# Self attention: row maxima of two heads at once on row groups, and score tiles of one key tile per bank

### What is the reference?

```python
# x: 4096 tokens, 128 features, taken as one sequence; 4 heads of d = 32, 4 experts
sx = einsum('bsh,ndh->bnsd', x, hl_w) + hl_b
q = einsum('bnsd,neod->bneso', sx, wq)      # a query per head and expert
k = einsum('bnsd,nod->bnso', sx, wk)        # a key per head
v = einsum('bnsd,nod->bnso', sx, wv)
scores = einsum('bnesd,bntd->bnest', q, k) * d ** 0.5 + causal
att = softmax(scores, axis=-1)
qkv = einsum('bnest,bntd->bnesd', att, v)
...
```

### What does the change do?

The maxima of the heads 2n and 2n + 1 with the same expert are computed together. Their scores come from the high parts alone (32 rows a head, straight from the tiles of the projections), with each head on its own group of rows of TensorE; a maximum is over 1024 keys in two banks. The order of the turns becomes expert by expert, with the heads inside. The maxima of a pair of turns are placed among the units of the two turns ahead of it, and those of the first two turns stand ahead of everything. The tile of scores holds one key tile in one bank instead of two in two, and the exponential is taken per key tile.

```diff
-    RING_SHARE = 0.92
+    PAIR_SHARE = 1.94
...
-            pm = k.ps(ctx, "sa_pm", [P, 2, CW])
-            pt = k.ps(ctx, "sa_pt", [P, 2, 2, OWN])
+            pm = k.ps(ctx, "sa_pm", [P, 2, GROUP])
+            pt = k.ps(ctx, "sa_pt", [P, 2, OWN])
...
-            KB = [(t, w) for t in range(OT_N) for w in range(2 * (t + 1))]
-            RING = len(KB) + 1
+            KB = [(t, w) for t in range(OT_N) for w in range(t + 1)]
+            USES = 2 * len(KB) + 1
...
-                    plan += [(j, "scores", g, j), (j + 1.0, "low", g, j), (j + LAG + 0.3, "values", g, j), (j + LAG_LOW + 0.35, "values_low", g, j)]
+                    plan += [(j, "scores", g, (j, 0)), (j + 0.5, "scores", g, (j, 1)), (j + 1.0, "low", g, j), (j + LAG + 0.3, "values", g, j), (j + LAG_LOW + 0.35, "values_low", g, j)]
...
-            plan = [(-1, "ring", 0, i) for i in range(RING)]
+            plan = [(-2, what, 0, i) for i in range(len(KB)) for what in ("pair", "max_a", "max_b")] + [(-1, "row", 0, 0)]
+            for p in range(1, G // 2):
+                for i in range(len(KB) + 1):
+                    at = (p - 1) * 2 * PJ + place((i + 0.5) / (len(KB) + 1) * PAIR_SHARE)
+                    if i < len(KB):
+                        plan += [(at, "pair", p, i), (at + 0.3, "max_a", p, i), (at + 0.9, "max_b", p, i)]
+                    else:
+                        plan += [(at, "row", p, 0)]
...
+            def data(g):
+
+                e, h = divmod(g, H)
+                return h, h * E + e
...
-                            mm = nc.tensor.matmul(pm[:, u % 2], QS[0:MR, g, t * P:(t + 1) * P], KS[0:MR, g // E, w * CW:(w + 1) * CW],
-                                                  start=True, stop=True)
+                    def pair(p, i):
+
+                        u = p * USES + 2 * i
+                        if u >= 1:
+                            pe.wait_ge(reduced, u)
+                        t, w = KB[i]
+                        for part in range(2):
+                            keys = slice((2 * w + part) * CW, (2 * w + part + 1) * CW)
+                            for x in range(2):
+                                e, h = divmod(2 * p + x, H)
+                                rows = slice(h * DH, (h + 1) * DH)
+                                mm = nc.tensor.matmul(pm[:, (u + x) % 2, part * CW:(part + 1) * CW], qhi[rows, e, t * P:(t + 1) * P], khi[rows, keys],
+                                                      start=True, stop=True)
+                                if part == 1:
+                                    mm.then_inc(scored, 1)
...
+                        if v >= 2:
+                            pe.wait_ge(probs, v - 1)
+                        if j == 0 and i == 0 and g % 2 == 0:
+                            pe.wait_ge(reduced, (g // 2 + 1) * USES)
+                        nc.tensor.matmul(pt[:, v % 2, o:OWN], KS[0:KR, h, (2 * j + i) * P:(2 * j + i + 1) * P],
+                                         QS[0:KR, d, o:OWN], start=True, stop=False, skip_group_check=True)
+                        nc.tensor.matmul(pt[:, v % 2, o:o + (i + 1) * QSTEP], k.identb[:], causTb[:, (1 - i) * QSTEP:2 * QSTEP], start=False, stop=True,
+                                         skip_group_check=True).then_inc(trans, 1)
...
-                            nc.scalar.activation(Pr[:, u % PSL, :, o:OWN], pt[:, u % 2, :, o:OWN], ACT.Exp).then_inc(probs, 1)
+                            for i in range(2):
+                                v = 2 * u + i
+                                act.wait_ge(trans, v + 1)
+                                nc.scalar.activation(Pr[:, u % PSL, i, o:OWN], pt[:, v % 2, o:OWN], ACT.Exp).then_inc(probs, 1)
...
+                    def maximum(p, i, x):
+
+                        u = p * USES + 2 * i + x
+                        t, w = KB[i]
+                        m = mx[:, p % 2, x, t, w:w + 1]
                         dve.wait_ge(scored, u + 1)
...
+                        if w < t:
                             dve.tensor_reduce(m, pm[:, u % 2], AX.X, ALU.max).then_inc(reduced, 1)
```

More of the change, by code:

```diff
@@ L1440, in stage_self_attention @@
         causAb = k.sb(outer, "sa_causAb", [P, GROUP], BF16)
+        khi = k.sb(outer, "sa_khi", [P, N], F16)
+        qhi = k.sb(outer, "sa_qhi", [P, E, OWN], F16)
         causTb = k.sb(outer, "sa_causTb", [P, 2 * QSTEP], BF16)
@@ L1476, in stage_self_attention @@
             ones_row = k.sb(ctx, "sa_ones_row", [1, CW], F16)
-            khi = k.sb(ctx, "sa_khi", [P, N], F16)
             klo = k.sb(ctx, "sa_klo", [P, N], F16)
-            qhi = k.sb(ctx, "sa_qhi", [P, E, OWN], F16)
             qlo = k.sb(ctx, "sa_qlo", [P, E, OWN], F16)
@@ L1623, in stage_self_attention @@
             Pl = k.sb(ctx, "sa_probs_lo", [P, PSL, 2, OWN], F16)
[L1624 to L1627, removed]
+            mx = k.sb(ctx, "sa_mx", [P, 2, 2, OT_N, OT_N], F32)
+            junk = k.sb(ctx, "sa_junk", [P, 2, GROUP], BF16)
+            mc = k.sb(ctx, "sa_mc", [P, 2, 2, OT_N], F32)
+            mh = k.sb(ctx, "sa_mh", [P, 2, 2, OT_N], F16)
             rd = k.sb(ctx, "sa_rd", [P, OT_N], F32)
@@ L1651, in low @@
                 o = first_query(u % PJ)
-                eng.wait_ge(probs, u + 1)
+                eng.wait_ge(probs, 2 * (u + 1))
                 eng.tensor_tensor(Pl[:, u % PSL, :, o:OWN], Pr[:, u % PSL, :, o:OWN], high(u, o), ALU.subtract).then_inc(done, 1)
@@ L1669, in turn_plan, with place @@
                 for j in range(PJ):
-                    plan += [(j, "scores", g, j), (j + 1.0, "low", g, j), (j + LAG + 0.3, "values", g, j), (j + LAG_LOW + 0.35, "values_low", g, j)]
+                    plan += [(j, "scores", g, (j, 0)), (j + 0.5, "scores", g, (j, 1)), (j + 1.0, "low", g, j), (j + LAG + 0.3, "values", g, j), (j + LAG_LOW + 0.35, "values_low", g, j)]
                 end = PJ - 1 + LAG_LOW + 0.35
                 plan += [(end + 0.1, "sums_out", g, 0), (end + 1.6, "by_token", g, 0), (end + 1.7, "results", g, 0)]
-                if g + 1 < G:
-                    plan += [(at_share((i + 0.5) / RING * RING_SHARE), "ring", g + 1, i) for i in range(RING)]
                 return [(at + g * PJ, *rest) for at, *rest in plan]
-            plan = [(-1, "ring", 0, i) for i in range(RING)]
+            def place(share):
+                turn = int(share)
+                return turn * PJ + at_share(share - turn)
+            plan = [(-2, what, 0, i) for i in range(len(KB)) for what in ("pair", "max_a", "max_b")] + [(-1, "row", 0, 0)]
[6 more added lines that the diff above has]
+                        plan += [(at, "row", p, 0)]
             for g in range(G):
@@ L1702, in use_ring, with row @@
+                    def row(p):
+                        u = p * USES + USES - 1
+                        pe.wait_ge(reduced, u - 1)
+                        pe.wait_ge(mcol, 3 * (p + 1))
+                        for x in range(2):
                             for t in range(OT_N):
-                                mm = nc.tensor.matmul(pm[0:1, u % 2, t * P:(t + 1) * P], mh[:, g % 2, t:t + 1], ident16[:],
+                                mm = nc.tensor.matmul(pm[0:1, u % 2, x * CW + t * P:x * CW + (t + 1) * P], mh[:, p % 2, x, t:t + 1], ident16[:],
@@ L1704, in use_ring, with scores @@
                                                       start=(t == 0), stop=True, skip_group_check=True)
-                        else:
-                            t, w = KB[i]
-                            mm = nc.tensor.matmul(pm[:, u % 2], QS[0:MR, g, t * P:(t + 1) * P], KS[0:MR, g // E, w * CW:(w + 1) * CW],
-                                                  start=True, stop=True)
                         mm.then_inc(scored, 1)
-                    def scores(g, j):
-                        u = g * PJ + j
+                    def scores(g, j, i):
+                        v = 2 * (g * PJ + j) + i
+                        h, d = data(g)
@@ L1714, in scores @@
                         o = first_query(j)
[L1715 to L1721, removed]
@@ L1722, in scores @@
-                        nc.tensor.matmul(pt[:, u % 2, 0, o:o + QSTEP], k.identb[:], causTb[:, QSTEP:2 * QSTEP], start=False, stop=True,
-                                         skip_group_check=True)
-                        nc.tensor.matmul(pt[:, u % 2, 1, o:o + 2 * QSTEP], k.identb[:], causTb[:], start=False, stop=True,
+                        if v >= 2:
+                            pe.wait_ge(probs, v - 1)
+                        if j == 0 and i == 0 and g % 2 == 0:
+                            pe.wait_ge(reduced, (g // 2 + 1) * USES)
@@ L1732, in values @@
                             pe.wait_ge(summed_out, g)
-                        pe.wait_ge(probs, u + 1)
+                        pe.wait_ge(probs, 2 * (u + 1))
+                        h, d = data(g)
                         for i in range(2):
-                            nc.tensor.matmul(po[:, o:OWN], Vb[:, 2 * j + i, g // E], high(u, o)[:, i], start=(j == 0 and i == 0), stop=False,
```

(61 more changed lines are left out.)

### Where does the old version spend its time?

The page is one execution under the profiler, slowest core; times in us unless marked ns, Lnnn a source line. Parts: engine busy times, 40 slices in busy tenths (PEclk is TensorE's granted clock), DMA queues, the critical chain, the costliest instruction groups (busy, mean ns, idle before and its releaser), DMA issues. The chain is left out here.

```text
span 1869.9 us, 36639 instructions; the slowest of 8 cores (1853.2 to 1869.9 us)
## 1 busy us (share of the span) xinstructions
PE 1633.3 (87%) x13628; PEld 1035.2 (55%) x13628; DVE 1467.8 (78%) x2772; ACT 1115.6 (60%) x1903; POOL 1055.5 (56%) x877
## 2 busy tenths in 40 slices
PE   2698888888997999899999999999997789999982
PEld 2688888887544444444444444444554356666661
DVE  4699999996677877788888878888523788888865
ACT  0155444455585577687878778778885444444441
POOL 0298888885442077555555555555562366666660
PEclk9999999998798999899999999999998899999995
DMA  6655666521222013232323232323000400000000
GB/s 192 222 167 177 181 180 175 177 68 23 68 91 64 1 57 114 80 102 79 103 69 111 70 98 74 110 72 103 13 1 28 111 1 1 1 2 1 1 1 10
DMA packets 49960, 149.66 MB, mean 80 GB/s; under 512 B 10197, under 2 KB 14357, under 8 KB 49654
## 3 DMA queue, kind: packets, MB, share of 16 engines
q1 hardware_dynamic: 49206, 145.75, 25.7%
q0 software_dynamic: 576, 1.57, 0.3%
HBM read 141.86 MB, written 0.26 MB: 76 GB/s over the span
## 5 line engine op out<-in xcount | busy, mean ns | idle before, releaser
L1097 POOL TENSOR_TENSOR ga_probs_lo<-ga_probs,ga_probs_hi 128x512 f16<-128x512 f32 x363 | 446.2, 1231 | 370.9 <-ACT ga_probs_hi L1259 364.2
L370 POOL TENSOR_TENSOR gat_logits<-gat_logits,gat_nm 128x512 f32<-128x512 f32 x240 | 315.0, 1346 | 96.7 <-DVE gat_logits L409 96.7
L1255 ACT ACTIVATE ga_probs<-ga_pt 128x512 f32<-128x512 f32 x512 | 300.2, 586 | 112.1 <-PE ga_pt L1351 110.5
L1259 ACT ACTIVATE ga_probs_hi<-ga_probs 128x512 f16<-128x512 f32 x512 | 323.4, 632 | 47.8 <-ACT ga_probs L1255 1.5
L1116 DVE CUSTOM_DVE_ANT_0 ga_junk<-ga_pm,ga_nm 128x1024 bf16<-128x1024 f32 x256 | 311.6, 1217 | 45.8 <-PE ga_pm L1304 41.4
L512 PE MATMUL gat_po<-gat_V,gat_probs 128*128 128x129 f32 x2048 | 283.2, 290 | 33.9 <-ACT gat_probs L469 33.9
L469 ACT ACTIVATE gat_probs<-gat_logits,gat_f2s 128x512 f32<-128x512 f32 x256 | 181.6, 723 | 179.4 <-POOL gat_logits L370 130.8
L1653 POOL TENSOR_TENSOR sa_probs_lo<-sa_probs 128x1024 f16<-128x1024 f32 (+2 forms) x192 | 216.5, 1141 | 125.2 <-ACT sa_probs L1779 124.7
L512 PEld LDWEIGHTS gat_po<-gat_V,gat_probs 128*128 128x128 f32 x2048 | 252.8, 198 | 46.9 <-ACT gat_probs L469 42.3
L1779 ACT ACTIVATE sa_probs<-sa_pt 128x1024 f32<-128x1024 f32 (+15 forms) x256 | 159.8, 625 | 177.7 <-PE sa_pt L1724 176.2
L1351 PEld LDWEIGHTS ga_pt<-identb,ga_nm 128*128 128x128 bf16 x2048 | 160.1, 98 | 125.6 <-issue 5.7
(11 more groups left out here) (347 smaller groups left out, 2927.4 us busy)
## 6 DMA issues: line engine op xcount, KB each, us to landing
gat_adj<-in_adjT SPq DMA_DIRECT2D x128, 512.0 KB, 3.8
ga_adj<-in_adj SPq DMA_DIRECT2D x128, 512.0 KB, 3.6
in2T<-in_inlayer2T SPq DMA_DIRECT2D x1, 2048.0 KB, 10.6
sa_KS<-sa_khi SPq DMA_DIRECT2D x16, 128.0 KB
sa_QS<-sa_qhi POOLq DMA_DIRECT2D x8, 128.0 KB, 3.9
sa_KS<-sa_klo SPq DMA_DIRECT2D x8, 128.0 KB
sa_causA<-in_causal_rows SPq DMA_DIRECT2D x1, 512.0 KB
sa_QS<-sa_qlo POOLq DMA_DIRECT2D x4, 128.0 KB, 4.6
```

What stands on the lines that cost most here:

```text
L370: pool.tensor_tensor(L[:, u % LS], L[:, u % LS], NM[:, c % 2, j], ALU.add).then_inc(masked_pool, 1)
L1097: pool.tensor_tensor(Pl[:, n % HSL], Pr[:, n % PSL], Ph[:, n % HSL], ALU.subtract).then_inc(lows_pool, 1)
L1255: nc.scalar.activation(Pr[:, n % PSL], pt[:, n % 2], ACT.Exp).then_inc(probs, 1)
L1259: nc.scalar.activation(Ph[:, n % HSL], Pr[:, n % PSL], ACT.Copy).then_inc(highs, 1)
```

### What were the times without the change?

| what | us |
|---|---|
| time, median of 3 runs (1868.25 to 1874.34) | 1869.13 |
| the profiled execution | 1872.08 |
| its span on the slowest core | 1869.9 |
| turns of the self attention in it, first scores to last output copy | 1498.0 to 1821.5 |
| one turn, 1600.20 to 1620.50: TensorE busy | 18.72 |
| the same: VectorE busy | 17.92 |
| the same: ScalarE busy | 9.97 |
| the same: GpSimd busy | 13.59 |

### What happened to the run time?

The kernel now needs 3.1% more time.

The changed kernel takes 1925.89 us (median; 1921.04 to 1943.28) against 1871.74 us before, a ratio of 1.0312 with a 95% interval of 1.0228 to 1.0397. The ratios, and the differences worked out from them, leave out executions in a slower state of the chip that comes up with any kernel (of the four of the kernel before, one, at 1897.12 us). By its ratio the change costs about 58 us. The forecast was 1877 us, 8 us above the 1869.13 us known then, with 1894 us, 25 us above, as the upper edge of the range.

What follows compares the result with a forecast made beforehand. TensorE and VectorE were both taken as near their limit in a turn, each waiting for the other through two maxima banks. Terms +24 - 10 - 4 summed to +10 us; forecast 1877 us, range 1856 to 1894, chance of slower 0.53.

Steps and rivals of the forecast that it cites:

- the prologue: Before the first scores, wholly exposed: two heads' maxima come first, near 40 us against 16.0 for one head, 24 us more.
- fourteen turns: Seven pairs of self attention turns with maxima: 39.3 us for two turns against 40.7, about 10 us saved.
- a turn that loses its maxima: Turn 14 of the self attention has no maxima left to make and was to save about 4 us.
- the exponentials per key tile: In the turns, ACT's split exponentials were to rise from 10 to near 13 us a turn and stay hidden.
- The ten rounds: Ahead of the first scores, TensorE's matmuls and VectorE's maxima for two heads alternate: ten rounds of about 3.8 us.
- VectorE's work: In the turns, twenty maxima of 512 columns become ten of 1024; with fewer row copies some 2 us a turn saved.

### Why was the prediction wrong?

The forecast was 1877 us, 8 us slower than before, with the sum +24 us for the prologue, -10 us for fourteen turns and -4 us for a turn that loses its maxima. The kernel took 1925.89 us, about 58 us more than before. The direction was right; the size was not, because what the new score tiles do to TensorE's order, and to its clock, was put at nothing.

**The main cause, which the prediction missed: the new score tiles.** The prediction said only that the exponentials per key tile raise ScalarE from 10 to near 13 us a turn and stay hidden. ScalarE's busy time rose only to 11 to 12 us a turn. But put alone on the kernel before, with everything else as it was, the new score tiles took 1927.78 us, 55 us more than before, which the intervals cannot tell from the 58 us of the whole change. The reason is where the second tile of a unit (two key tiles of scores) stands in TensorE's order: behind the low values of two units before, which wait for GpSimd, which waits for the exponential of that unit's second tile. With four banks, so that banks play no part, the kernel before with split tiles took 1926.18 us with the second tile behind those values (late) and 1883.58 us with it ahead of them (early): by the ratios to the kernel before (1.0285 and 1.0045) about 45 us for one place in a queue. In turns at full clock the place itself costs less: a turn with maxima took 21.46 against 20.65 us, and the last turn of such late tiles 18.4 (measured with two banks) against 15.46 us. The rest of the 45 us goes with the clock, as told below. On the changed kernel the same move brought 1906.59 us, 19 us less.

The prediction looked at neither the order of the plan's entries nor the halved depth, which is a second, smaller limit. On the kernel before with split tiles and the second early, two banks cost 1908.40 against 1883.58 us with four, by the ratios 31 us, and at full clock a turn took 22.40 against 20.65 us. With the tile late they cost nothing that can be told from noise (1927.78 against 1926.18).

**A second step missed: the clock.** The turns were priced as if TensorE kept its full clock, as in all turns of before from the second to the last. In the slowest core of the changed kernel the granted clock fell to 0.50 for some microseconds five times in the turns. One such fall: TensorE waited 1.12 us for VectorE's low part, which stood behind two maxima of 1024, and from 1584.5 to 1593.0 us the stretch had the lower level (1.2 in place of 2.4 GHz) with TensorE busy all through.

```profile
1582.44 0.33 PE L1770 MATMUL sa_po<-sa_probs_lo,sa_Vh 128*65 128x160 f16 x2 [1.12 <-DVE sa_probs_lo L1653]
```

```profile
1584.50:1593.00 8.50, 8.50 (x43) 4.59 (x42) 6.41 (x9) 3.63 (x7) 3.52 (x3) 0.50 0.00 0
```

That the clock costs time and is not just seen beside the loss was shown on the kernel before with late split tiles: six matmuls of no use, put into a wait of 1.44 us in each turn, held the clock and took the kernel from 1927.78 to 1894.78 us, its turns from 23.9 to 21.4 us. So of the 55 us that the score tiles cost there, about 34 came through the clock. In the changed kernel itself the clock was not held by such a test. Two turns in a row with hardly a fall took 42.90 us (1723.31 to 1766.21), the next two 45.58 us (to 1811.79). Its turns at full clock took 21.19 and 21.72 us alternately; at that pace the 13 turns from the second on (1543.46 to 1833.88) would have taken 278.7 in place of 290.4 us. So an estimate of the clock's share is about 12 of the 30 us that the 16 turns grew by. The Trainium skill, page "TensorE: Matmul & The Clock Gate", section "HAM oscillation — how this bites in real kernels", tells of a kernel in which waits between bursts of matmuls, there for transfers, let the clock fall, so that the next burst starts cold. The falls behind 1.12 and 1.44 us here agree with it; that such a wait is not always followed by a fall is told in the last section.

**The prologue was right in kind and near in size.** Two heads' maxima ahead of the first scores were put at 24 us more; they took 38.01 against 16.75 us, 21.3 us more. The ten rounds were put at 3.8 us and took 3.5.

**The maxima in the turns gave nothing at full clock.** Fourteen turns were put at -10 us, from 39.3 us for two turns against 40.7. At full clock two turns took 42.9 us in the changed kernel, and as much (twice 21.45) in the kernel before with the late score tiles alone: this fits a length set by the loop of the score tiles. VectorE's work fell by about 1 us a turn against before, where 2 were forecast, and TensorE's busy time, 19.1 us, stayed above before's 18.78, since the score tiles alone had raised it to 19.59. By difference (turns of 353.5 us in the changed kernel, 371 us on most cores of the kernel before with the late tiles alone) the rest of the change still gave back about 18 us. Some 14 of these came in the turns with maxima, where the granted clock fell less (0.94 against 0.86 over 1560 to 1800 us). That this is near the 10 us forecast is luck. With the second tile early the maxima do give something at full clock: two turns took 41.1 us in the changed kernel (20.00 and 21.09) against 44.8 (twice 22.40) in the kernel before with the early tiles. These are differences of two kernels; the new maxima with the old score tiles were not run.

**The turn that loses its maxima gained nothing on the kernel before.** The last turn but one was to save 4 us; it took 19.11 us where it had taken 19.07 with them, because the loop of the score tiles holds the turns without maxima at 18.4 to 19.1 us. Against the late score tiles alone, where it took 22.50 us at a granted clock of 0.88, it gained 3.4 us; against the same with the clock held (20.60 us) it gained 1.5 us.

### What carries over to other kernels?

When a tile is cut in two, look at what stands between the halves in the program order of the engine that makes them: a wait on work that needs the second half makes a loop, and more banks did not shorten it here (1926.18 us with four, 1927.78 with two). Banks mattered once that loop was open (1883.58 against 1908.40), so test both together, in a small square of four kernels. And where a change adds waits of a microsecond to TensorE, read the granted clock stretch by stretch: the waits may cost less than the slow matmuls behind them.

### What did the runs show of the hardware?

Added work made a kernel faster: with the score tiles split and the second one late, six more matmuls of 512 columns in each of the turns took about 34 us off, since TensorE's wait of 1.44 us was then no longer followed by matmuls at a granted clock of 0.50.

The wait by itself does not decide. In the kernel before, TensorE's wait for the last maxima of a turn (17.3 us in 13 turns, 1.33 us each) left the clock at 1.00. In the kernel with the late tiles the same wait of 1.44 us left it at 1.00 in two turns (matmuls at 1536.21 and 1557.66) and was followed by 0.50 in the third (1579.12), with the same matmuls around it. Why it fell behind the one and not behind the other is open.
